# A two-layer language tower on one core: the two batch streams of the layer-1 attention run in step instead of half a period apart

### Which function is being tuned?

```python
# B, T, C = 8, 512, 256; D = 512; 8 experts, K = 2, CAP = 1024, H = 1024
def _L1_attn_ref(hs, Wq, bq, Wk, bk, Wv, bv, Wg, bg, Wo, bo):
    q, k, v = hs @ Wq + bq, hs @ Wk + bk, hs @ Wv + bv
    gate = sigmoid(hs @ Wg + bg)
    # chunks of 128: causal softmax inside a chunk, plain linear attention to all earlier chunks
    local = einsum('bncd,bnkd->bnck', softmax(causal(qc @ kc.T / sqrt(D))), vc)
    cross = qi @ state ; state += ki.T @ vi          # chunk by chunk
    return ((local + cross) * gate) @ Wo + bo

def _L1_ffn_ref(x, rw1, rb1, rw2, rb2, ew1, eb1, ew2, eb2):
    logits = relu(x @ rw1 + rb1) @ rw2 + rb2
    vals, ids = top_k(logits, 2)
    pos = cumsum(one_hot(ids), axis=0) - 1           # a token's place in its expert, over all batches in order
    disp = zeros((E, CAP, C)).at[ids, pos].add(x)    # tokens sent to their experts
    h = relu(disp @ ew1 + eb1) ; eo = h @ ew2 + eb2
    return (eo[ids, pos] * softmax(vals)).sum(over the two experts)

h = h + _L1_attn_ref(_layernorm(h), ...)
h = h + _L1_ffn_ref(_layernorm(h), ...)
```

### What does the change do?

```diff
--- before.py
+++ after.py
@@ -2056,7 +2056,7 @@
     HG = 4
-    PERIOD, LAG = 88, 44
+    PERIOD, LAG = 88, 0
     OFF = [0, 512, 896, 1152]
```

### What did one profiled run look like?

The page is one execution under the profiler, slowest core; times in us unless marked ns, Lnnn a source line. Parts: engine busy times, 40 slices in busy tenths (PEclk is TensorE's granted clock), DMA queues, the critical chain, the costliest instruction groups (busy, mean ns, idle before and its releaser), DMA issues. The chain is left out here.

```text
span 3640.7 us, 59096 instructions
## 1 busy us (share of the span) xinstructions
PE 3267.0 (90%) x22219; PEld 2133.5 (59%) x22219; DVE 1750.5 (48%) x5006; ACT 1636.2 (45%) x3844; POOL 484.2 (13%) x512
## 2 busy tenths in 40 slices
PE   1888898969999999988999999998799998599995
PEld 1757565635666666665666666665455554366663
DVE  3766666556666668754455555444334342100003
ACT  1636463526767665544555554553243423122221
POOL 4110202012121111110000000000012222211110
PEclk9999999989999999999999999999899999799997
DMA  6010101031212121214011010001211000221214
GB/s 242 23 33 23 33 23 33 12 113 47 53 46 53 50 55 49 50 43 131 13 40 40 30 39 25 28 30 33 93 25 30 18 12 12 95 73 37 78 43 150
DMA packets 155864, 187.33 MB, mean 51 GB/s; under 512 B 32617, under 2 KB 128916, under 8 KB 153536
## 3 DMA queue, kind: packets, MB, share of 16 engines
q1 hardware_dynamic: 145856, 175.02, 16.1%
q0 software_dynamic: 9728, 8.55, 0.9%
HBM read 92.38 MB, written 63.14 MB: 43 GB/s over the span
## 5 line engine op out<-in xcount | busy, mean ns | idle before, releaser
L1289 ACT ACTIVATE E<-sm,nm 128x256 f32<-128x256 f32 (+1 forms) x512 | 240.3, 472 | 248.6 <-DVE nm L1227 243.6
L1374 PE MATMUL psR<-zT,wqk 128*128 128x512 f32 x512 | 249.2, 611 | 2.7 <-ACTq L1270 2.7
L2267 POOL DMA_INDIRECT disp_dram<-x,put x64 | 63.2, 987 | 1391.3 <-DVE put L2398 1372.4
L606 ACT ACTIVATE E<-psA 128x1024 f32<-128x1024 f32 x176 | 179.2, 1027 | 71.9 <-PE psA L727 34.5
L1227 DVE CUSTOM_DVE_ANT_0 sm<-psS,mask 128x256 f32<-128x256 f32 (+1 forms) x512 | 169.5, 387 | 63.6 <-PE psS L1391 41.5
L1587 PE MATMUL psR<-uT,wkv 128*128 128x384 f32 x512 | 188.3, 496 | 2.2 <-ACT wkv L1747 2.2
L1593 PE MATMUL psR<-wkv,uT 128*128 128x512 f32 x384 | 181.7, 603 | 0.0
L1174 POOL TENSOR_TENSOR rot<-prod 128x512 f32<-128x512 f32 x64 | 81.5, 1273 | 648.7 <-DVEq L1204 648.6
L1961 ACT COPY eT<-psT 128x384 f32<-128x384 f32 x256 | 110.0, 483 | 105.3 <-PE psT L2018 105.3
L1951 ACT ACTIVATE E<-psS,nm 128x129 f32<-128x129 f32 (+1 forms) x256 | 104.5, 421 | 107.9 <-DVE nm L1892 107.9
L1391 PE MATMUL psS<-qk 64*128 64x256 f32 (+1 forms) x1024 | 132.3, 377 | 19.8 <-DMA qk<-rot 18.5
(11 more groups left out here) (403 smaller groups left out, 6969.3 us busy)
## 6 DMA issues: line engine op xcount, KB each, us to landing
qk<-rot SPq DMA_DIRECT2D x512, 64.0 KB, 2.0
h<-h_dram SPq DMA_DIRECT2D x24, 512.0 KB, 5.1
disp_dram<-blank SPq DMA_DIRECT2D x4, 2048.0 KB, 15.7
x<-x_dram SPq DMA_DIRECT2D x16, 512.0 KB, 4.4
slot_dram<-zeros SPq DMA_DIRECT2D x8, 1024.0 KB, 7.8
w_first<-ew_dram SPq DMA_DIRECT2D x8, 1024.0 KB, 6.6
xd<-disp_dram SPq DMA_DIRECT2D x8, 1024.0 KB, 4.8
w<-ew_dram SPq DMA_DIRECT2D x8, 1024.0 KB, 8.6
```

The costliest lines, as they stand in the source:

```text
L606: nc.scalar.activation(EX[k][:, i % 2, :], psA[:, :, :].rearrange("p q n -> p (q n)"), ACT.Exp, scale=HD ** -0.5).then_inc(w.exp_done, 1)
L1289: last = nc.scalar.activation(E[:, k, q, 2 * P - w:], sm[:, k, q, 2 * P - w:], ACT.Exp, bias=nm[:, k, q:q + 1], scale=-1.0, accum_out=rs[: ...
L1374: last = nc.tensor.matmul(ps, w, zT[:, b % 2, c, :], start=(c == 0), stop=(c == 1))
```

### How long did it take before?

| | before |
|---|---|
| time, median of 3 runs | 3641.94 us (3641.16 to 3643.38) |
| the profiled execution: its time / its span | 3642.47 us / 3640.7 us |
| granted TensorE clock, mean of the span | 0.958 |
| PE busy in the span | 3267.0 us (90%) |
| DVE / ACT / POOL busy | 1750.5 / 1636.2 / 484.2 us |
| first layer-1 transpose to the last scatter of the router | 2579.0 to 3125.5 us |
| PE / DVE / ACT busy from 2579 to 3100 us | 477.76 / 200.35 / 182.13 us |

### Did it help?

Slower: a run takes 1.1% more time than it did.

| | before | after |
|---|---|---|
| median time | 3641.69 us (3641.16 to 3643.38, 4 runs) | 3681.22 us (3680.81 to 3683.90, 4 runs) |
| ratio to before | | 1.011, 95% interval 1.0096 to 1.0124 |
| span of the profiled execution | 3640.7 us | 3679.0 us |
| granted TensorE clock, mean | 0.958 | 0.948 |

The change costs 39.5 us. The forecast gave "slower" a chance of 0.95 and put it at 2.1%; the measured loss of 1.1% is clear of the noise, but only half of that.

The account below looks back on a forecast made before the run. TensorE was taken to set the pace in the layer-1 attention and router stage. The terms 20 + 42 + 15 + 20.5 + 2 - 21 gave +78 us, to 3720 us, range 3694 to 3746 us.

Parts of the forecast that it names:

- The normalisation: Between output projection and router's hidden layer: TensorE's wait of 4.83 us becomes about 6.3 us, four times instead of once, +20 us.
- A turn boundary: Routing chains of both streams between turns: some 17 us less about 3 us of matmul work, 14 us at three boundaries, +42 us.
- Two batches' scatters at the end: GpSimd at the stage's end: 22 us of scatters for the final batch, now two batches end together, +20.5 us.
- the start: Start of the layer-1 attention and router stage: costs 2 us more.
- Covered waits: Waits for gated values before the output projection (13.7 us), transposed tiles and masks, covered by the other stream: about -21 us.
- Matmuls after a gap run slowly: First matmuls and transposes after each of six further gaps run slowly, 2.5 us each, +15 us; 32 took 16.16 us, not 13.8.
- The way to the other side: Partner's neighbouring matmuls cover both serial stretches, table loads and covered waits save some 20 us: about 3640 us; faster 0.03.

### Why was the prediction right in direction and twice too large?

What the measured 39.5 us are. With both streams at the same stage nobody fills the serial stretches. TensorE waits 5.88 and 0.39 us at each of four normalisations, where before it did so once, for 4.83 us (+20 us). At the three turn boundaries it waits 2.52 + 5.3 + 3.8 us in the mean (+35 us). The two last batches' scatters stand in one row (+19.6 us up to the expert layer). Given back: 35 us of short waits of before, and 6 us of matmul time. Several runs bear on this. With the prefix copy given a semaphore of its own, which takes most of the slot chains off TensorE's waits, the kernel with the streams in step took 3656.4 us instead of 3681.2, and the same edit half a period apart changed nothing (3641.3 against 3641.1). With the last batch's 16 scatters left out it took 3664.9 us. And with a lag of 20 or 10 stages it took 3624.1 and 3629.7 us, faster than at 44: the closeness by itself costs nothing. No run changes the normalisation or the clock alone; their shares are read from the two traces.

Step by step:

- *The normalisation goes from one wait of 4.83 us to four of about 6.3 us, +20 us.* Right: 6.27 us each, +20 us.
- *A turn boundary takes some 17 us, less 3 us of matmul work inside it, so 14 us each, +42 us.* The length was right: from the first mask chain's start to the second stream's next transposes it is 17.9 us. But the waits in it are 11.6 us, as the small matmuls inside run at a granted clock of 0.50 and take 6.3 us instead of 3. Those 3 us a boundary stand with the slow matmuls below.
- *Two batches' scatters at the end, +20.5 us.* Right within a microsecond (+19.6), the start too (+1.3 for 2).
- *Covered waits give back 21 us.* Mis-sized: 35 us. All waits of 0.67 to 0.81 us went with the 13.7 us for the gated values, 28 of them: the twin piece of work fills each. These waits stood in the list of TensorE's waits before, 2560 to 3075 us, whose lines for gated values, transposed tiles and masks alone sum to 32 us:

```profile
PE psA L2574 <- DVE og L2346: 13.7, 8, 2.9
PE psX L2490 <- ACT xT L2416: 6.1, 8, 0.8
PE psX L2603 <- DVE mm L2381: 5.7, 7, 0.8
PE psA L2499 <- ACT xT L2416: 3.4, 5, 0.7
PE psA L2583 <- ACT xT L2416: 3.4, 5, 0.7
```

- *Matmuls after a gap run slowly, +15 us.* This is the step that failed. The slow ones after the new gaps are there: the transposes of the input take 30.7 us for 19.0, the router's small matmuls and transposes of logits 17.7 for 12.1, the first matmuls of the attention 31.4 for 30.3, together +18.4 us, some 9 us of it inside the turn boundaries. The hidden layer's matmuls, which the price was read from, are not among them: 64 take 27.76 us, full pace. But the sum took the kernel before to be at full pace but for its end. It was not: its output projection ran at a granted clock of 0.70 to 0.83 in all eight batches. In step it runs at 1.00 and takes 56.3 us for 73.9, and other lines give 7 us more. The clock thus gave 6 us back instead of costing 15.

Boundaries and slow matmuls together were put at 57 us and measured 53. The waits gave back 14 us more than forecast, and the faster matmuls gave 24.5 us that the sum did not hold. With the 4 us between 57 and 53 these are 42 of the 78 us forecast; with the smaller misses at the start and the end and the 3.7 us ahead of the stage, that is the measured difference within about a microsecond. The way to the other side, that neighbouring matmuls cover the serial stretches, did not come about: with lag 0 both streams' pieces of a stage are neighbours, but both hang on the same chain of VectorE. It comes about with 10 stages of lag, where the waits for the scaling and the slots inside the stage are gone.

The Trainium skill, *TensorE: Matmul & The Clock Gate*, Part 1, says that a monitor sets the array's clock by how busy it has been recently. The trace agrees: before, the output projection of the last batch ran at 0.71, behind waits of 0.81 and 1.54 us, and in step it ran at 1.00, behind a full row of matmuls.

What stays open: a lag of 20 stages was forecast at 3605 us and took 3624. The trace names 13.4 us of new waits, for one stream's additions and softmax on VectorE, which stand in its list behind the partner's routing chain. And 7.6 us came back in an unexplained wait when the last batch's scatters were left out.

### What carries over to other kernels?

The offset of two interleaved streams is to be chosen by what stands opposite what: write down the stretches in which the bounding engine has little to do, and pick an offset that puts each of them, in both directions, opposite full work. Half a period is no rule: here it put the output projection right behind the partner's routing, and 20 of 88 stages are 18 us faster. Before adding a price for slow matmuls after new gaps, read the granted clock of each piece of the kernel as it is; the same price may already be paid elsewhere and fall away. Where a chain becomes exposed, look which instruction of it the other engine needs: a semaphore after the copy out of PSUM, instead of after the whole chain, was worth 25 us with the streams in step, and nothing half a period apart.

### What did the runs show of the hardware that was not expected?

- Two waits of 0.81 and 1.54 us, with ten tiny matmuls between them that take some 1.3 us, stand ahead of seven of the eight output projections before, and the granted clock of the next 8 to 10 us is 0.71 to 0.83 there. A single wait ahead of the projection did not settle it: after one of 2.94 us the clock was 0.70 in the kernel before and 1.00 in the kernel half a period apart with the prefix copy's own semaphore; after one of 1.57 us, with 10 stages of lag, it stayed at 1.00 in three of four cases. The whole stretch from first transpose to last logits has 0.95 in the kernel before and 0.98 with 20 stages of lag.
- GpSimd issues indirect scatters one every 1.285 us (0.98 busy and 0.30 of issue; now and then one takes longer, as with a pause of 2.17 us in the last row of before) whatever they carry: those of 128 rows of 256 values and those of 128 single values are alike. Here the number of scatters, not their bytes, sets the length of the row.
- Code ahead of the stage, the same in all kernels, reached the stage's first load at moments up to 8 us apart in the profiles (2547.2 to 2555.3 us), so differences of a few microseconds are read inside the stage.
